# State-space row: where the last two x tiles are activated and transposed

### What is the reference?

```python
zxbcdt = jnp.einsum('btd,pd->btp', x, W_in)          # x is layer-normed
z = zxbcdt[..., :D_INNER]
xBC = zxbcdt[..., D_INNER:D_INNER + CONV_DIM]
dt = jax.nn.softplus(zxbcdt[..., D_INNER + CONV_DIM:] + dt_bias)
conv = conv_b + sum((xp[:, k:k + T, :] * conv_w[:, k] for k in range(D_CONV)))
xBC = jax.nn.silu(conv)                              # the activated x, B and C
...
h = h * dA_t[:, :, None, None] + jnp.einsum('bh,bn,bhp->bhpn', dt_t, B_t, x_t)
y_t = jnp.einsum('bhpn,bn->bhp', h, C_t)
...
y = y * jax.nn.silu(z)                               # the gated result
y = y * jax.lax.rsqrt(jnp.mean(y * y, axis=-1, keepdims=True) + RMS_EPS) * norm_w
return jnp.einsum('bti,di->btd', y, W_out)
```

### What does the change do?

ScalarE activates x tiles 6 and 7 of row m at the start of step 6, ahead of the high half of row n's gated result, where it did so behind it. TensorE transposes the second half of row m's x (`turn_x` 2 and 3) in front of round 7, where it did so behind it. No instruction is added, dropped or changed.

```diff
--- before.py
+++ after.py
@@ -521,6 +521,8 @@
                         split_in(SPLIT_Z[k])
                     if not ssm and k == 5:
                         split_out()
+                    if ahead and k == 6:
+                        conv_silu(m, v, 6, 7)
                     if ssm:
                         high(n, k)
                     if ahead:
@@ -548,7 +550,6 @@
                             conv_silu(m, v, 4, 5)
                             z_silu(m, 5)
                         if k == 6:
-                            conv_silu(m, v, 6, 7)
                             z_silu(m, 6)
                             for h in range(BCAST):
                                 decays(m, h)
@@ -944,13 +945,13 @@
                     if ahead:
                         if k == 4:
                             masked(m)
+                        if k == 7:
+                            turn_x(m, v, 2)
+                            turn_x(m, v, 3)
                         round_of(m, k)
                         if k == 5:
                             turn_x(m, v, 0)
                             turn_x(m, v, 1)
-                        if k == 7:
-                            turn_x(m, v, 2)
-                            turn_x(m, v, 3)
                         if k == 3:
                             running_sums(m)
                     if ssm and k > 0:
```

### What does the profiler show before the change?

How to read it: one execution, slowest core, us unless ns; L and a number is a source line. 1 busy time by engine, 2 the same in 40 slices (tenths; PEclk the granted TensorE clock), 3 DMA queues, 4 the chain that set the end, 5 groups by cost and what they waited for, 6 DMA issues and landing times. The chain is left out here.

```text
span 1751.7 us, 30383 instructions
## 1 busy us (share of the span) xinstructions
PE 1536.8 (88%) x8720; PEld 1118.1 (64%) x8721; DVE 1158.8 (66%) x2321; ACT 896.1 (51%) x2052; POOL 914.6 (52%) x1101
## 2 busy tenths in 40 slices
PE   4799999999999999999946888999998838999984
PEld 4688888888888888888723555666655636444431
DVE  5788877778877789777726889888986673000000
ACT  4766677666777666777715433544334350322221
POOL 0244444444344444444445877787877216566653
PEclk9899999999999999999977999999999855999997
DMA  5222222222212222222234211222233184344442
GB/s 181 85 99 99 93 74 83 108 98 99 92 57 96 99 100 91 86 79 85 99 118 153 61 46 45 69 77 65 88 100 109 55 254 176 72 75 77 77 76 44
DMA packets 104506, 164.01 MB, mean 94 GB/s; under 512 B 30209, under 2 KB 56833, under 8 KB 104129
## 3 DMA queue, kind: packets, MB, share of 16 engines
q1 hardware_dynamic: 86224, 126.39, 22.1%
q0 software_dynamic: 9376, 19.55, 6.2%
q10 hardware_dynamic: 8784, 16.78, 2.6%
HBM read 125.91 MB, written 35.74 MB: 92 GB/s over the span
## 5 line engine op out<-in xcount | busy, mean ns | idle before, releaser
L1414 PE MATMUL conv_whole<-kv,toep 128*128 128x512 f32 x640 | 351.5, 631 | 24.1 <-DVE prods L1300 24.1
L819 PE MATMUL ring<-xn_hi,win_hi 128*128 128x256 f32 x1088 | 322.8, 297 | 14.7 <-ACT zs L454 9.6
L819 PE MATMUL ring<-xn_lo,win_hi 128*128 128x256 f32 x1088 | 308.5, 284 | 0.0
L819 PE MATMUL ring<-xn_hi,win_lo 128*128 128x256 f32 x1088 | 307.9, 283 | 0.0
L377 POOL TENSOR_TENSOR yz<-ysum,zs 128x256 f32<-128x256 f32 x128 | 103.2, 806 | 312.3 <-DVE ysum L712 312.3
L618 DVE SCALAR_TENSOR_TENSOR xc<-xraw,convw,xc 128x256 f32<-128x256 f32 x384 | 232.4, 670 | 0.0
L819 PEld LDWEIGHTS ring<-xn_hi,win_hi 128*128 128x128 f32 x1088 | 207.3, 191 | 37.0 <-issue 16.0
L1416 PEld LDWEIGHTS conv_half<-kv,toep 128*128 128x128 f32 x640 | 124.2, 194 | 158.4 <-issue 158.4
L819 PEld LDWEIGHTS ring<-xn_lo,win_hi 128*128 128x128 f32 x1088 | 208.5, 192 | 0.7
L819 PEld LDWEIGHTS ring<-xn_hi,win_lo 128*128 128x128 f32 x1088 | 207.6, 191 | 0.0
L487 ACT ACTIVATE mix<-mix,cum_neg 128x256 f32<-128x256 f32 (+1 forms) x512 | 183.8, 441 | 3.3 <-POOL mix L398 2.9
(11 more groups left out here) (254 smaller groups left out, 3339.9 us busy)
## 6 DMA issues: line engine op xcount, KB each, us to landing
mix<-sums SPq DMA_DIRECT2D x64, 768.0 KB, 5.8
xt<-in_x SPq DMA_DIRECT2D x16, 512.0 KB, 3.6
xr<-in_x SPq DMA_DIRECT2D x16, 512.0 KB, 3.7
x<-xr SPq DMA_DIRECT2D x16, 512.0 KB, 2.8
ke<-in_ctx SPq DMA_DIRECT2D x32, 256.0 KB, 4.0
toep<-padded SPq DMA_DIRECT2D x32, 256.0 KB, 3.8
xn<-xn_b ACTq DMA_DIRECT2D x32, 256.0 KB, 2.0
out<-x SPq DMA_DIRECT2D x32, 256.0 KB, 3.6
```

The costliest lines, as they stand in the source:

```text
L819: mm = nc.tensor.matmul(out, l[a], r[b], start=i == 0, stop=i == len(pairs) - 1)
L1414: nc.tensor.matmul(yw[lb][:], toep[:, u, (lb - mb) * P:(lb - mb + 1) * P], kv[:, u, mb, 0:WB], start=mb == 0, stop=mb == lb)
```

### What were the times without the change?

| what | value |
|---|---|
| time, median of 3 runs | 1757.89 us (1757.64 to 1762.48) |
| the profiled execution, its own time | 1753.42 us |
| its span in the profile | 1751.7 us |
| TensorE busy (matmuls) | 1536.8 us, 88% |
| VectorE busy | 1158.8 us, 66% |
| ScalarE busy | 896.1 us, 51% |
| GpSimd busy | 914.6 us, 52% |
| TensorE, of the 770.0 us from 100 to 870 us | 748.03 us |

### What happened to the run time?

The kernel now needs 0.75% less time.

The kernel with the change took 1744.62 us in the median of four executions (1743.17 to 1745.78); the kernel before, beside it, 1758.74 us (1757.64 to 1762.48). The ratio is 0.9925, with a 95% interval of 0.9907 to 0.9943: 14.1 us gained. Timed once more in a longer series, on another chip, the same kernel gave 0.9939 (0.9920 to 0.9959), 10.9 us.

What follows compares the result with a forecast made beforehand. TensorE was taken as the fullest engine, held once a row by its xdt wait behind ScalarE's chain; 14 rows at 0.62 us, 8.7 us, cut to 8.3 us, gave 1757.9 to 1749.6 us, range 1744.5 to 1756.5.

Steps and rivals of the forecast that it cites:

- 0.62 us a row leaves the chain: Step 6, ScalarE: moving two x activations takes 0.62 us from the chain to exponentials, mask products, xdt and next transposes.
- TensorE's wait had room for the gain: Transposes of the next row's normed x: TensorE's wait for xdt, 1.26 us a row, has room for 0.62 us.
- another wait at the head of the next row: Condition on the forecast 1749.6 us: the gain must not be met by another wait where the next row begins.
- the activations fit into ScalarE's idle time: ScalarE, step 6: the activations, 0.71 us, fit whole into 3.66 us idle, ending two microseconds before the high half is wanted.
- the x transposes' new place brings nothing by itself: TensorE, round 7: transposes merely change places with a round; VectorE still takes them behind the mask products, so no gain.
- the prediction's strongest way to slower: Transposes in front of the round wait about 1 us in each of 15 rows, ending near 1768 us; slower 0.06.
- the start, ahead of row 0, costs nothing: Before the first row TensorE starts that round later, while activations are awaited, but has slack there; nothing counted.
- a few rows wait less than that at this place, so 8.3 us: TensorE's wait for xdt: some rows wait under 0.62 us, so the 14-row sum of 8.7 us becomes 8.3 us.

### Why the gain was forecast rightly, and what its size missed

The forecast was 8.3 us, from 1757.9 to 1749.6 us; measured were 1758.74 and 1744.62 us. The main cause: at step 6 ScalarE activated two x tiles between the gated result's high half and the exponentials, and those 0.62 us stood in a chain that set the row's length: exponentials, mask products, xdt, transposes of the next normed x, and with them the next row. The change put them into idle time. With the activations moved alone the kernel took 1746.84 us against 1758.96 us, and the state-space rows 764.6 us against 773.7 us, nearly as with the whole change (764.2 us). (The rows are measured in the traces between markers, the four small matmuls that sum a row's squares: from those of row 0 to those of row 15.)

That 0.62 us a row leaves the chain: right, and in its exact size. From the squares of row 0 to those of row 9 two traces of the kernel before take 476.9 and 477.3 us and two of the changed kernel 471.5 and 471.6 us; the difference of the means, 5.6 us over nine rows, is 0.62 us a row. Fourteen rows give 8.6 us, of which thirteen, 8.0 us, lie between the markers. When the z activation was taken ahead as well, another 0.48 us left the same piece of ScalarE's work, and the rows from 0 to 13 took 6.0 us less again: the forecast that TensorE's wait had room for the gain holds beyond this change. Nor did another wait at the head of the next row take the gain back, as the forecast had required: over the nine rows TensorE's waits there, for the low part of the normed x, are 1.5 us before and 1.4 us after.

That the activations fit into ScalarE's idle time without holding the high half up: right. In the row followed they started at 534.12 and were through two microseconds before the gated result came at 536.83.

That the x transposes' new place brings nothing by itself: right in the changed kernel, where every second row takes 52.0 us with it and without it. Without the activations ahead it costs: with the transposes alone in front, they then waited 25.0 us over 14 rows for the activations, and the kernel took 1763.23 us, ratio 1.0019. This wait was the prediction's strongest way to slower, about 1 us in each of 15 rows, which it put at about 10 us above before without adding the sum up; even with the activations left behind it cost only 3.3 us, since the wait that it makes replaces the wait for xdt (17.6 us, then none) and is not added to it.

That the start, ahead of row 0, costs nothing: right. TensorE stood 9.6 us in front of round 7 before, and 9.95 us in front of the transposes after. The idle time in front of the rounds' matmuls, in the page of after, is 5.4 us where it was 14.7 us, 9.6 us of it for a z activation; and TensorE's timeline in the body ahead of row 0 shows where that went:

```profile
span 1743.7 us, 30383 instructions
...
PE 1536.3 (88%) x8720; PEld 1117.5 (64%) x8721; DVE 1159.0 (66%) x2321; ACT 898.2 (52%) x2052; POOL 914.4 (52%) x1101
...
L820 PE MATMUL ring<-xn_hi,win_hi 128*128 128x256 f32 x1088 | 322.1, 296 | 5.4 <-DVE xn_lo L606 5.2
...
```

```profile
...
66.02 1.97 PE L937 MATMUL turn<-ident,xc 128*128 128x128 f32 x8 [9.95 <-ACT xc L461]
...
73.42 1.23 PE L813 MATMUL turn<-ident,xt 128*128 128x128 f32 x8 [0.21 <-DVE xdt L692]
...
```

Counted from the first x transposes of each execution, the transposes of the next normed x come no later: 73.42 less 52.18 is 21.2 us, against 71.00 less 48.56, 22.4 us, before. Nor is it a gain that can be counted: from the start of the span, row 0's squares come at 125.2 and 125.0 us in two traces of before and at 127.0 and 124.8 us in two of the changed kernel.

Where the size missed: the forecast was 8.3 us and 1749.6 us; the first series gave 14.1 us and 1744.62 us, a second, on another chip, 10.9 us and 1746.99 us, the rows in the traces 8.4 to 9.4 us. The first median lies only 0.1 us above the lower end of the range forecast, 1744.5 us, so that it fell inside owes something to luck. The step that failed is "a few rows wait less than that at this place, so 8.3 us". The cause was the clock and no lack of room. One waited 0.17 us for xdt and one 0.78 us in the kernel before because TensorE itself came late to the spot: in the row ahead of each its clock had dropped to half behind a wait of 1.68 us:

```profile
...
653.60 1.31 PE L812 MATMUL turn<-ident,xt 128*128 128x128 f32 x8 [1.68 <-DVE xdt L691]
...
706.42 1.32 PE L812 MATMUL turn<-ident,xt 128*128 128x128 f32 x8 [0.17 <-DVE xdt L691]
...
813.69 1.32 PE L812 MATMUL turn<-ident,xt 128*128 128x128 f32 x8 [0.78 <-DVE xdt L691]
...
```

Windows of the kernel before, around the drop ahead of each of those two rows and in a row without one; columns: busy us of TensorE, its weight loads, VectorE, ScalarE and GpSimd, then TensorE's granted clock, DMA share and GB/s:

```profile
...
640.00:664.00 24.00, 22.29 (x156) 19.78 (x158) 15.10 (x31) 19.39 (x45) 11.49 (x17) 0.93 0.17 63
746.00:770.00 24.00, 22.29 (x159) 19.66 (x155) 15.05 (x29) 18.46 (x43) 11.71 (x16) 0.93 0.20 74
586.00:610.00 24.00, 22.48 (x172) 19.53 (x169) 14.65 (x28) 19.13 (x45) 11.04 (x16) 1.00 0.18 63
...
```

A granted clock of 0.93 over 24 us is a stretch at the lower of the two levels, 1.2 in place of 2.4 GHz. Its start in the row of the first window, behind the wait at 653.60, in TensorE's timeline of before:

```profile
...
654.99 0.28 PE L819 MATMUL ring<-xn_hi,win_lo 128*128 128x256 f32 x1
...
655.27 0.41 PE L819 MATMUL ring<-xn_lo,win_hi 128*128 128x256 f32 x1
655.48 0.41 PE L819 MATMUL ring<-xn_hi,win_lo 128*128 128x256 f32 x1
...
```

The same matmul goes from 0.28 to 0.41 us, and from one start every 0.12 us to one every 0.21 us. After the change the longest of these waits is 1.14 us, and in none of the three traces with the activations ahead and the z activation in its place does such a stretch occur between 100 and 850 us; the two traces of before have two and one. In the second trace of the kernel before, where the second of the two stretches is missing, the row behind it waits 1.29 us for xdt in place of 0.78 us, and the rows in all are 0.9 us shorter. So the shorter wait also seems to spare the clock now and then, some tenths to one microsecond each time, which I had not counted; that the length of the wait decides it rests on these few stretches. With them the traces add up: 8.0 us for thirteen rows and about 1 us for two stretches make the 9.4 us between the markers, but for some tenths in the last rows.

What stays open: the traces give about 9 us, the medians 14.1 and 10.9 us. The spare 2 to 5 us could be more stretches at half clock in the executions of before that were timed but not traced, or chance in the long convolution behind the state-space rows, which varies by 8 us among executions of programs that are identical there. Neither was shown, and the clocks on record give the first little support: the 19 executions of before that were timed beside the experiments have a mean granted clock of 0.939 to 0.944, 0.942 in the mean, and the two traced ones, about 5 us faster, have 0.942 too. The intervals of the two series, 10.0 to 16.4 us and 7.2 to 14.1 us, have 10.0 to 14.1 us in common, so by both a true difference near 10 us is possible, and a larger one is not excluded.

### What carries over to other kernels?

An engine that is busy half of the time can still set the pace: look for the wait of the fullest engine, follow its releaser backwards engine by engine, and take out of that chain whatever doesn't need the event that restarts it. Work that is ready earlier belongs in the idle time before that event, not behind it. Size the gain by the difference of start times in the chain (0.62 us here, not the 0.71 us that the two activations last), and before calling a short wait a lack of room, see whether the waiting engine came late by a slower clock.

### What did the runs show of the hardware?

After a single wait of 1.67 or 1.68 us in otherwise dense matmuls TensorE's clock fell, now and then, to its lower level directly behind it: after two of five such waits in one trace of the kernel before, after one of five in the other, and after five of the nine waits of 1.83 to 2.21 us in the kernel with the transposes alone in front. After waits of at most 1.33 us it did not happen in any trace between 100 and 850 us. So the same wait in the same program can cost a stretch at half clock or not. The Trainium skill, TensorE: Matmul & The Clock Gate, section Part 1: The HAM clock gate, describes the clock as gated by recent activity between exactly two levels, 1.2 and 2.4 GHz; the trace agrees with the two levels, by the matmul starts 0.21 and 0.12 us apart.

The long convolution, which the change doesn't touch, took 476.6 us in the trace after (from the start of its first matmul, which turns q, to that of its last), 476.7 to 480.2 us in four other traces, 483.2 us in the one with the z activation ahead too and 484.3 us in the one with the activations moved alone. The windows of that stage, after, and with the activations moved alone:

```profile
...
923.30:1399.90 476.60, 438.78 (x1919) 277.68 (x1920) 387.24 (x596) 198.86 (x454) 344.39 (x316) 0.95 0.26 72
...
```

```profile
...
921.60:1405.90 484.30, 447.09 (x1919) 281.89 (x1920) 386.85 (x596) 198.87 (x454) 344.30 (x316) 0.94 0.25 70
...
```

The number of matmuls is the same (1919 recorded), TensorE is busy 438.78 and 447.09 us with them, and the granted clock is 0.95 and 0.94. The busy times of VectorE, ScalarE and GpSimd agree within 0.4 us. So 8 us of the span go with TensorE's clock in a stage where its stretches at half clock fall differently from execution to execution: more than half of what this change gains, and the reason to measure one stage by its own markers.
